# A decoder kernel: lower masks by an add, picks for pairs of tiles, block maxima kept as fp16

## The chip, the cores and the metric

The kernel runs on one core of one Trainium2 chip. The metric is the device time of one execution in microseconds (us), the median of several. TensorE multiplies matrices, VectorE (DVE in the rows), ScalarE (ACT) and GpSimd (POOL) work on tiles of 128 partitions, SyncE (SP) issues the DMAs. Each engine runs its own instructions in order and waits on semaphores for the others.

## What is computed

Two decoder layers on x of shape (2, 512, 256). The part that the change touches is the first layer's cross attention: 16 heads of 16 channels in each of 2 batches, so 32 heads with 512 queries against 1024 keys. Of each row of the softmax only the 64 largest values are kept and rescaled:

```python
soft = jax.nn.softmax(scores, axis=-1)          # scores: 512 x 1024 for each of 32 heads
vals, idx = jax.lax.top_k(soft, 64)
hard = zeros_like(soft).at[..., idx].set(vals)
hard / (hard.sum(axis=-1, keepdims=True) + 1e-09)   # then times the values
```

Before and after it stand linear attention, feed-forward blocks and the second layer. The change renames a few semaphores there and nothing else.

## The kernel before, in words

The cross attention ("stage b") runs a pipeline over heads; a head's 512 queries are four tiles k = 0 to 3 of 128 rows. In the slot of head s, four heads are in work: the scores of head s+1 are multiplied and copied out (`b_scores`, `b_copy`), the pivots of head s are found on VectorE, head s-1 ("one") is picked, head s-2 ("two") is turned, weighted and attended, head s-3 ("three") is written out. The order on each engine is written out by hand in a function `b_slot` for each engine; four slots are one pass of a hardware loop.

The pivot. VectorE takes the 8 largest of each of 16 blocks of 64 scores (`b_block`, L1454, MAX8 into `b_cand`, f32), subtracts a mean while casting to fp16 (L1494), merges the lists in a network of maxima and minima (L1502 to L1512, 15 steps, L1516) and so gets a value near the 57th largest of each row; its negative goes to `b_npiv` (L1527), which releases semaphore b_pivot. One block maximum of the next head's tile 0 is put into each of the first 16 gaps of this chain (`fill`).

The pick. With the pivot, ScalarE counts the scores above it (`b_sign`, L1035), and GpSimd writes a mask of large numbers (`b_above_of`, L1258). TensorE multiplies the scores again and adds the mask (`b_below`, L571 then L590), so that VectorE finds the next 8 scores below the pivot in PSUM (L1469, MAX8 over 1024). `b_least` then takes the one of nine candidates that is the 64th largest (L1467 a mask by the count, L1472 the pick): it waits for `b_below` and for the count of its tile, and does all three operations tile by tile. GpSimd writes the mask of what is not selected (`b_unsel_of`, L1267).

The rest. `b_turn` multiplies the scores a third time, transposed, with shift and mask (L611, L612, L614; eight per head), ScalarE takes the exponential (`b_weights`, L1052), `b_attend` multiplies with the values (L624, eight key tiles in 16 instructions), ScalarE copies the result (`b_out_row`, L1058), `b_back` transposes it (L634), `b_output` divides (L1534 to L1537). `b_total` (L1044) sums the exponentials of all scores, `b_shifts` and `b_shift_row` (L599, L1063) lay out each row's maximum.

The orders that matter. TensorE, for k = 0 to 3: (`b_back` at k = 2), `b_below` k, two `b_turn`, and for k = 1, 2, 3 `b_scores` k-1; then `b_shifts`, `b_scores` 3, all of `b_attend`. ScalarE, for each k: sign k, weights 2k, total k-1, weights 2k+1, copy k-1, and at k = 1, last, `b_out_row`; then total 3, shift row, copy 3. GpSimd: `b_values` (L1273), above 0, above 1, unsel 0, above 2, unsel 1, above 3, unsel 2, unsel 3, log (L1279). VectorE: blocks 1, blocks 2, least 0, blocks 3 and so on, least 1, least 2, output, least 3, then the pivots. A score buffer is free for the copy of head s+1 once `b_unsel` and `b_total` of head s-1 have read it. At the end of the stage a check of all picks (L1597 to L1612) sets a flag; where it is set, the whole attention is done again by a plain method of MAX8 and MATCH_REPLACE.

The two GpSimd masks differ in one operator:

```python
# above, L1258: scalar b_npiv, then STEEP = 2.0 ** 100
nc.gpsimd.tensor_scalar(above_top[:, k % 2, :], b_x[...], b_npiv[...], STEEP, ALU.add, ALU.mult)
# unsel, L1267: scalar b_ext column 10, the pick
nc.gpsimd.tensor_scalar(unsel_top[...], b_x[...], b_ext[:, j % 2, k, 10:11], -STEEP, ALU.subtract, ALU.mult)
```

## Time and profile before

| | us |
|---|---|
| median of 3 runs (1741.25 to 1747.95) | 1743.4 |
| the profiled execution | 1746.0 |
| its span in the trace | 1744.2 |
| busy in the span: PE / DVE / ACT / POOL | 1336.2 / 1129.9 / 845.9 / 672.6 |
| mean granted TensorE clock, share of 2.4 GHz | 0.81 |

Stage b's heads run from about 185 us to 1296 us of the span. A timeline row reads: start in us, duration in us, engine, line, operation, output and input tiles, count of merged instructions, and in brackets how long the engine sat idle before it and which instruction ended that. Where several instructions are merged, the duration is from the first's start to the last's end. A L590 or L571 row of two instructions is one `b_below` half or one tile of scores; rows L611, L612 and four of L614 are one `b_turn`.

### The profile page before, as it was taken

Reading aid. Unit: us, or ns where it says so; the run is one execution under the profiler, and the core shown is the slowest. Engines: PE = TensorE matmul, PEld = TensorE weight load, DVE = VectorE, ACT = ScalarE, POOL = GpSimd, SP = SyncE. Lnnn points to the kernel's source line nnn. Section 1 sums busy time; section 2 is a strip of 40 time slices with the busy share of each in tenths; the row PEclk is TensorE's granted clock in tenths of the full one; section 3 lists DMA queues with packets and bytes.
Section 4 is the critical chain, followed back from the end, with each engine's and each line's share of the span. In section 5 each row is a group of like instructions: output and inputs, shape, how many; then the busy total and the mean of one; then the engine's idle time right before and its main releaser. Section 6 shows DMA issues by size and latency. Waiting matters only on the chain.

```text
span 1744.2 us, 22328 instructions
## 1 busy us (share of the span) xinstructions
PE 1336.2 (77%) x5296; PEld 574.6 (33%) x5296; DVE 1129.9 (65%) x5369; ACT 845.9 (48%) x1540; POOL 672.6 (39%) x343
## 2 busy tenths in 40 slices
PE   6794378777777877787778777787863679999987
PEld 2451022222222222222222223222221345555664
DVE  4536877776786677767676676677527755553645
ACT  5324356454655555555455545545421247776241
POOL 0300766565655555655565556555610100000000
PEclk9796578877887788778777787888776889999978
DMA  7014000000000000000000000000000031110001
GB/s 277 0 52 144 1 10 13 15 10 10 14 14 10 9 18 10 9 9 18 10 9 9 17 12 9 10 19 1 1 11 9 1 98 45 44 44 18 1 1 49
DMA packets 34513, 46.25 MB, mean 27 GB/s; under 512 B 5187, under 2 KB 27253, under 8 KB 33653
## 3 DMA queue, kind: packets, MB, share of 16 engines
q1 hardware_dynamic: 34420, 45.32, 7.9%
q14 instruction: 71, 0.57, 0.1%
q8 instruction: 22, 0.36, 0.1%
HBM read 36.39 MB, written 8.91 MB: 26 GB/s over the span
## 4 chain that ended last, share of the span: by engine, by line
PE 46%; DVE 32%; ACT 9%; issue 8%; POOL 2%; DMA 1%; SPq 1%; ACTq 0%; DVEq 0%; POOLq 0%; another core or an unknown queue 0%
PE wide L571 5%; DVE work L1454 5%; DVE work L1512 5%; PE wide L495 4%; PE wide L614 4%; DVE work L1511 4%; PE wide L612 4%; PE bank L801 4%; PE wide L590 4%; PE wide L611 3%; PE bank L634 3%; PE wide L488 3%; DVE work L1469 3%; ACT work L1028 3%; PE wide L791 2%
## 5 line engine op out<-in xcount | busy, mean ns | idle before, releaser
L1267 POOL TENSOR_SCALAR work<-work 128x1024 uint8<-128x1024 f32 x128 | 474.4, 3706 | 202.5 <-DVE work L1472 186.0
L1454 DVE MAX8 work<-work 128x8 f32<-128x64 f32 x2048 | 315.8, 218 | 8.3 <-ACT work L1028 8.3
L571 PE MATMUL wide<-work,w_conv2T 128*128 128x512 bf16 x512 | 204.4, 503 | 92.7 <-ACT work L1028 62.7
L1035 ACT ACTIVATE sq<-work 128x1024 bf16<-128x1024 f32 x128 | 146.1, 1141 | 236.6 <-DVE work L1527 236.6
L1467 DVE TENSOR_SCALAR work<-below,work 128x9 f32<-128x9 f32 x128 | 36.0, 281 | 259.7 <-PE wide L590 140.1
L590 PE MATMUL wide<-w_qkvT,halved 128*128 128x512 bf16 x256 | 114.6, 543 | 115.7 <-POOL w_qkvT L1258 115.7
L1258 POOL TENSOR_SCALAR w_qkvT<-work 128x1024 uint8<-128x1024 f32 x128 | 143.4, 1121 | 73.6 <-DVE work L1527 64.7
L1469 DVE MAX8 work<-wide 128x8 f32<-128x1024 f32 x128 | 156.6, 1223 | 0.0
L1028 ACT ACTIVATE work<-wide 128x1024 f32<-128x1024 f32 x128 | 131.1, 1024 | 50.8 <-POOL work L1267 28.5
L1044 ACT ACTIVATE w_qkvT<-work 128x1024 bf16<-128x1024 f32 x128 | 146.8, 1147 | 0.0
L1052 ACT ACTIVATE xin<-wide 128x512 f32<-128x512 f32 x128 | 76.0, 594 | 136.9 <-PE wide L614 136.9
L1052 ACT ACTIVATE yT<-wide 128x512 f32<-128x512 f32 x128 | 76.0, 594 | 128.3 <-PE wide L614 128.3
L624 PE MATMUL bank<-yT,work 128*17 128x512 f32 x256 | 130.2, 656 | 0.0
L611 PE MATMUL wide<-w_conv2T,work 128*128 128x512 bf16 x256 | 128.5, 502 | 0.0
L614 PE MATMUL wide<-halved,work 128*128 128x128 bf16 x1024 | 123.5, 256 | 0.0
L612 PE MATMUL wide<-sq,ones_bf 3*128 3x512 bf16 x256 | 121.2, 474 | 0.0
L624 PE MATMUL bank<-xin,work 128*17 128x512 f32 x256 | 115.1, 592 | 0.0
L634 PE MATMUL bank<-ident,w_projT 17*128 17x17 f32 x256 | 56.3, 356 | 68.4 <-ACT w_projT L1058 68.4
L1512 DVE TENSOR_TENSOR work<-work 128x256 f16<-128x256 f16 x384 | 107.8, 281 | 0.0
L1511 DVE TENSOR_TENSOR work<-work 128x256 f16<-128x256 f16 x384 | 104.1, 271 | 1.5
L614 PEld LDWEIGHTS wide<-halved,work 128*128 128x128 bf16 x1024 | 69.8, 110 | 79.9 <-issue 79.9
L571 PEld LDWEIGHTS wide<-work,w_conv2T 128*128 128x128 bf16 x512 | 43.1, 113 | 154.3 <-ACT work L1028 72.5
(293 smaller groups left out, 2026.7 us busy)
## 6 DMA issues: line engine op xcount, KB each, us to landing
work<-bk_dram SPq DMA_DIRECT2D x64, 96.0 KB
bk_dram<-work SPq DMA_DIRECT2D x8, 384.0 KB, 5.7
w_conv2T<-bq_dram SPq DMA_DIRECT2D x64, 48.0 KB
work<-dq_dram SPq DMA_DIRECT2D x64, 48.0 KB
work<-dk_dram SPq DMA_DIRECT2D x64, 48.0 KB
vB<-in_ctxV SPq DMA_DIRECT2D x1, 2176.0 KB, 8.8
ctxT<-in_ctxT SPq DMA_DIRECT2D x1, 2048.0 KB, 17.8
work<-bk_dram SPq DMA_DIRECT2D x32, 64.0 KB
```

Source lines behind the costliest of these rows:

```text
L571: return nc.tensor.matmul(dst[:, 512 * hh:512 * hh + 512], b_q[:, j, k * P:(k + 1) * P], b_k[:, j, 512 * hh:512 * hh + 512], start=True, s ...
L590: last = nc.tensor.matmul(wide[1][:, 512 * hh:512 * hh + 512], halved[:], b_above[:, k % 2, 512 * hh:512 * hh + 512], start=False, stop=True)
L611: nc.tensor.matmul(ps, b_k[:, j, kt * P:(kt + 1) * P], b_q[:, j, :], start=True, stop=False)
L612: nc.tensor.matmul(ps, ones_bf[0:3, :], b_shiftT[0:3, j % 2, :], start=False, stop=False)
L614: last = nc.tensor.matmul(ps[:, k * P:(k + 1) * P], b_unsel[:, j % 2 * 4 + k, kt * P:(kt + 1) * P], halved[:], start=False, stop=(k == TB ...
L624: last = nc.tensor.matmul(bank[0][0:V1, :], b_vh[:, j % 2, kt * V1:(kt + 1) * V1], b_probs(kt), start=(kt == 0), stop=(kt == CTB - 1))
L1028: nc.scalar.activation(b_x[:, j % 2 * 4 + k, :], wide[0][:], ACT.Copy).then_inc(sem("b_s_copied"), 1)
L1267: nc.gpsimd.tensor_scalar(unsel_top[:, j % 2 * 4 + k, :], b_x[:, j % 2 * 4 + k, :], b_ext[:, j % 2, k, 10:11], -STEEP, ALU.subtract, ALU.m ...
L1454: return nc.vector.max(b_cand[:, j % 2, :, blk * TB + k], runs[:, :, blk, :])
L1469: next8 = stepped(nc.vector.max(b_ext[:, h, k, 1:9], wide[1][:]))
L1511: nc.vector.tensor_tensor(dst[:, :, 0], src[:, :, 0], src[:, :, 1], ALU.max)
L1512: steps(nc.vector.tensor_tensor(dst[:, :, 1], src[:, :, 0], src[:, :, 1], ALU.min))
```

## The change

What it does, in stage b:

- Lower masks by an add: `b_least` leaves the negative of the pick in `b_ext` column 10, and `b_unsel_of` adds it where it subtracted the pick.
- Picks for pairs: the MAX8 over 1024 becomes a function of its own, `b_next8`, one per tile, which waits for `b_below` alone. `b_least` runs once for two tiles, after `b_next8` of both and the counts of both, with three operations on 2 x 9 columns; it releases both tiles. `b_below` of the next tile waits for `b_next8` instead of `b_least`.
- Block maxima as fp16: `b_cand` is fp16, MAX8 writes it so, and the network reads it as it is. The mean and its six small operations and the cast fall away. The pivot is the merged value times 0.9994 (or 1.0006 for a negative one), its negative is written and released straight away. The negative maximum is kept in a new column 11 of `b_ext`, and the shift has two parts where it had three.
- Orders: on TensorE scores 0 and 1 stand behind the turns of k = 1 and k = 3, scores 2 and 3 behind the shifts, with four attends after each. On ScalarE `b_out_row` stands at k = 0 behind the first weights, copies 0 and 1 at k = 2 and 3, copies 2 and 3 at the end. On GpSimd `b_values` stands behind above 0 and above 1.
- The final check reads the sign accordingly (one more operation on 1152 columns) and tests the new column.

```diff
-        b_cand = b.take(2, 8, NLIST * TB)
+        b_cand = b.take(2, 8, NLIST * TB, dt=F16)
@@ TensorE
-                wait(pe, "b_least", i * 16 + (4 * j + k))
+                wait(pe, "b_next8", i * 16 + (4 * j + k))
...
-                    if more and k >= 1:
-                        b_scores(*nxt, k - 1)
+                    if more and k % 2:
+                        b_scores(*nxt, k // 2)
                 if one:
                     b_shifts(*one)
-                if more:
-                    b_scores(*nxt, 3)
-                if two:
-                    for kt in range(CTB):
-                        b_attend(*two, kt)
+                for k in range(2, TB):
+                    if more:
+                        b_scores(*nxt, k)
+                    if two:
+                        for kt in range(4 * k - 8, 4 * k - 4):
+                            b_attend(*two, kt)
@@ ScalarE
                         b_weights(*two, 2 * k)
+                    if three and k == 0:
+                        b_out_row(*three)
...
-                    if more and k >= 1:
-                        b_copy(*nxt, k - 1)
-                    if three and k == 1:
-                        b_out_row(*three)
+                    if more and k >= 2:
+                        b_copy(*nxt, k - 2)
...
                 if more:
+                    b_copy(*nxt, 2)
                     b_copy(*nxt, 3)
@@ GpSimd
-                                        -STEEP, ALU.subtract, ALU.mult).then_inc(sem("b_unsel"), 1)
+                                        -STEEP, ALU.add, ALU.mult).then_inc(sem("b_unsel"), 1)
...
-                b_values(head)
                 b_above_of(head, 0)
                 b_above_of(head, 1)
+                b_values(head)
@@ VectorE
+            def b_next8(i, j, k):
+                dve.wait_ge(sem("b_below"), i * 16 + (4 * j + k + 1))
+                gate(1)
+                nc.vector.max(b_ext[:, j % 2, k, 1:9], wide[1][:]).then_inc(sem("b_next8"), 1)
+            def b_least(i, j, u):
+                n, ext = 4 * j + 2 * u, b_ext[:, j % 2, 2 * u:2 * u + 2]
+                dve.wait_ge(sem("b_signs"), i * 16 + (n + 2))
+                skip = stepped(nc.vector.tensor_tensor(b_skip[:, u], below[:].unsqueeze(1).broadcast_to([P, 2, 9]),
+                                                       ext[:, :, 9:10].broadcast_to([P, 2, 9]), ALU.is_gt))
                 after(skip)
+                dve.wait_ge(sem("b_next8"), i * 16 + (n + 2))
+                after(stepped(nc.vector.scalar_tensor_tensor(out=b_pick[:, u], in0=b_skip[:, u], scalar=-MARK,
+                                                             in1=ext[:, :, 0:9], op0=ALU.mult, op1=ALU.subtract)))
+                nc.vector.tensor_reduce(ext[:, :, 10], b_pick[:, u], AX.X, ALU.min).then_inc(sem("b_least"), 2)
...
+                steps(nc.vector.tensor_reduce(b_max, cand[:, 0].rearrange("p l t -> p t l"), AX.X, ALU.max))
+                nc.vector.tensor_scalar(ext[:, :, 11], b_max, -1.0, None, ALU.mult)
+                steps(nc.vector.tensor_scalar(b_shift[:, h, :, 0], b_max, -1.0, None, ALU.mult))
+                nc.vector.tensor_tensor(b_shift[:, h, :, 1], ext[:, :, 11], b_shift[:, h, :, 0],
+                                        ALU.subtract).then_inc(sem("b_shift"), 1)
...
+                steps(nc.vector.tensor_reduce(b_q57, both.rearrange("p e t -> p t e"), AX.X, ALU.max))
+                nc.vector.tensor_scalar(b_d57[:, 0, :], b_q57, -1.0006, None, ALU.mult)
+                steps(nc.vector.tensor_scalar(b_d57[:, 1, :], b_q57, 1.0006, None, ALU.mult))
+                nc.vector.scalar_tensor_tensor(out=b_npiv[:, h, :], in0=b_q57, scalar=-0.9994, in1=b_d57[:, 0, :],
+                                               op0=ALU.mult, op1=ALU.max).then_inc(sem("b_pivot"), 1)
...
                     if one and k >= 1:
-                        b_least(*one, k - 1)
+                        b_next8(*one, k - 1)
+                    if one and k == 2:
+                        b_least(*one, 0)
+                if one:
+                    b_next8(*one, 3)
                 if three:
                     b_output(*three)
                 if one:
-                    b_least(*one, 3)
+                    b_least(*one, 1)
```

## Rows read from the trace of the kernel before

**Rows 1.** The page's part 4: the chain that ended last, shares of the span.

```profile
PE 46%; DVE 32%; ACT 9%; issue 8%; POOL 2%; DMA 1%; SPq 1%; ACTq 0%; DVEq 0%; POOLq 0%; another core or an unknown queue 0%
```

**Rows 2.** Timeline of POOL: the pair of upper masks that begins a head, five heads.

```profile
184.94 2.34 POOL L1258 TENSOR_SCALAR w_qkvT<-work 128x1024 uint8<-128x1024 f32 x2 [0.59 <-DVE work L1527]
...
691.63 2.33 POOL L1258 TENSOR_SCALAR w_qkvT<-work 128x1024 uint8<-128x1024 f32 x2 [2.29 <-DVE work L1527]
729.39 2.33 POOL L1258 TENSOR_SCALAR w_qkvT<-work 128x1024 uint8<-128x1024 f32 x2 [1.43 <-DVE work L1527]
763.22 2.33 POOL L1258 TENSOR_SCALAR w_qkvT<-work 128x1024 uint8<-128x1024 f32 x2 [1.25 <-DVE work L1527]
...
1245.79 2.33 POOL L1258 TENSOR_SCALAR w_qkvT<-work 128x1024 uint8<-128x1024 f32 x2 [3.87 <-DVE work L1527]
```

**Rows 3.** The chain of waits at a loop's turn: start, us, what.

```profile
691.52 2.86 issue
```

**Rows 4.** The page's part 5 (busy, mean ns | idle before): GpSimd's two masks.

```profile
L1267 POOL TENSOR_SCALAR work<-work 128x1024 uint8<-128x1024 f32 x128 | 474.4, 3706 | 202.5 <-DVE work L1472 186.0
L1258 POOL TENSOR_SCALAR w_qkvT<-work 128x1024 uint8<-128x1024 f32 x128 | 143.4, 1121 | 73.6 <-DVE work L1527 64.7
```

**Rows 5.** Timeline of PE, one slot: below, turns, back, scores, attends.

```profile
730.57 0.60 PE L590 MATMUL wide<-w_qkvT,halved 128*128 128x512 bf16 x2 [2.44 <-POOL w_qkvT L1258]
...
739.87 1.88 PE L634 MATMUL bank<-ident,w_projT 17*128 17x17 f32 x8 [2.37 <-ACT w_projT L1058]
...
742.51 1.06 PE L590 MATMUL wide<-w_qkvT,halved 128*128 128x512 bf16 x2
743.37 0.63 PE L611 MATMUL wide<-w_conv2T,work 128*128 128x512 bf16 x1
...
744.87 0.63 PE L611 MATMUL wide<-w_conv2T,work 128*128 128x512 bf16 x1
...
746.86 0.59 PE L590 MATMUL wide<-w_qkvT,halved 128*128 128x512 bf16 x2
747.29 0.38 PE L611 MATMUL wide<-w_conv2T,work 128*128 128x512 bf16 x1
...
748.15 0.38 PE L611 MATMUL wide<-w_conv2T,work 128*128 128x512 bf16 x1
...
752.43 1.03 PE L571 MATMUL wide<-work,w_conv2T 128*128 128x512 bf16 x2 [2.15 <-ACT work L1028]
...
761.51 0.61 PE L571 MATMUL wide<-work,w_conv2T 128*128 128x512 bf16 x2
```

**Rows 6.** Timeline of ACT, the same slot: weights 4, the count's end, copy 2.

```profile
745.11 0.60 ACT L1052 ACTIVATE xin<-wide 128x512 f32<-128x512 f32 x1 [4.17 <-PE wide L614]
...
749.16 0.21 ACT L1035 ACTIVATION_READ_ACCUMULATOR sq<-work 128x1 f32 x1
...
751.33 1.04 ACT L1028 ACTIVATE work<-wide 128x1024 f32<-128x1024 f32 x1
```

**Rows 7.** Timeline of DVE, the same slot, then its pivots.

```profile
729.38 2.12 DVE L1454 MAX8 work<-work 128x8 f32<-128x64 f32 x16
...
743.75 1.22 DVE L1469 MAX8 work<-wide 128x8 f32<-128x1024 f32 x1
...
749.47 0.23 DVE L1467 TENSOR_SCALAR work<-below,work 128x9 f32<-128x9 f32 x1 [3.37 <-ACT sq L1035]
...
751.27 0.26 DVE L1487 TENSOR_REDUCE work<-work 128x4 f32<-128x64 f32 x1
...
753.38 0.27 DVE L1502 TENSOR_TENSOR work<-work 128x256 f16<-128x256 f16 x1
...
761.32 0.28 DVE L1516 TENSOR_TENSOR work<-work 128x232 f16<-128x232 f16 x1
...
762.95 0.17 DVE L1527 TENSOR_SCALAR work<-work 128x4 f32<-128x4 f32 x1
```

**Rows 8.** Line L1489 alone: duration in ns, min/median/max.

```profile
L1489 DVE TENSOR_SCALAR work<-work x32: 158/611/782, 168.8 to 1234.2; 128x4 f32<-128x4 f32 x32
```

**Rows 9.** Timeline of DVE: the first operation of the final check.

```profile
1296.56 1.36 DVE L1597 TENSOR_TENSOR work<-work 128x1152 f32<-128x1152 f32 x1
```

More of the change, by code:

```diff
@@ L35 @@
 RANK = K_TOP - 7
-LOG = TB * 11
+LOG = TB * 12
 V1 = DH + 1
@@ L598, in b_shifts @@
                 for k in range(TB):
-                    last = nc.tensor.transpose(half(2, 0).bitcast(BF16)[0:3, k * P:(k + 1) * P],
-                                               b_shift[:, j % 2, k, 0:3], ident_bf[:])
+                    last = nc.tensor.transpose(half(2, 0).bitcast(BF16)[0:2, k * P:(k + 1) * P],
+                                               b_shift[:, j % 2, k, 0:2], ident_bf[:])
                 last.then_inc(sem("b_shift_tr"), 1)
@@ L1020, in _ @@
                 act.wait_ge(sem("b_rest"), g + 1)
-                nc.scalar.activation(b_part[:, g % 4, 1, :], b_rest[:, g % 2, :], ACT.Copy).then_inc(sem("b_part2"), 1)
+                nc.scalar.activation(b_part[:, g % 4, 1, :], b_rest[:, g % 2, :], ACT.Copy).then_inc(sem("part2"), 1)
             def b_copy(i, j, k):
@@ L1062, in b_shift_row @@
                 act.wait_ge(sem("b_shift_tr"), i * 4 + (j + 1))
-                nc.scalar.activation(b_shiftT[0:3, j % 2, :], half(2, 0).bitcast(BF16)[0:3, 0:S],
+                nc.scalar.activation(b_shiftT[0:2, j % 2, :], half(2, 0).bitcast(BF16)[0:2, 0:S],
                                      ACT.Copy).then_inc(sem("b_shiftT"), 1)
@@ L1460, in b_blocks @@
                 return stepped(ins)
-            def b_least(i, j, k):
-                h, n = j % 2, 4 * j + k
-                dve.wait_ge(sem("b_below"), i * 16 + (n + 1))
-                dve.wait_ge(sem("b_signs"), i * 16 + (n + 1))
-                skip = stepped(nc.vector.tensor_scalar(b_skip[:, k % 2, :], below[:], b_ext[:, h, k, 9:10], MARK,
-                                                       ALU.is_gt, ALU.mult))
-                next8 = stepped(nc.vector.max(b_ext[:, h, k, 1:9], wide[1][:]))
+            def b_next8(i, j, k):
[7 more added lines that the diff above has]
+                                                       ext[:, :, 9:10].broadcast_to([P, 2, 9]), ALU.is_gt))
                 after(skip)
-                after(next8)
-                nc.vector.tensor_tensor_reduce(out=b_pick[:, k % 2, :], in0=b_skip[:, k % 2, :], in1=b_ext[:, h, k, 0:9],
-                                               scale=1.0, scalar=MARK, op0=ALU.add, op1=ALU.max,
-                                               accum_out=b_ext[:, h, k, 10:11]).then_inc(sem("b_least"), 1)
+                dve.wait_ge(sem("b_next8"), i * 16 + (n + 2))
+                after(stepped(nc.vector.scalar_tensor_tensor(out=b_pick[:, u], in0=b_skip[:, u], scalar=-MARK,
+                                                             in1=ext[:, :, 0:9], op0=ALU.mult, op1=ALU.subtract)))
+                nc.vector.tensor_reduce(ext[:, :, 10], b_pick[:, u], AX.X, ALU.min).then_inc(sem("b_least"), 2)
             def b_pivots(i, j, fill):
@@ L1516, in b_pivots @@
                 steps(nc.vector.tensor_tensor(both, last[:, 0:RANK + 1, 0, :], last[:, RANK::-1, 1, :], ALU.min))
-                nc.vector.scalar_tensor_tensor(out=b_t1[:, 1, :], in0=b_t0, scalar=1.0 - 2.0 ** -16, in1=b_t1[:, 0, :],
-                                               op0=ALU.mult, op1=ALU.min)
-                steps(nc.vector.tensor_reduce(b_q57, both.rearrange("p e t -> p t e"), AX.X, ALU.max))
-                nc.vector.tensor_tensor(b_left, b_neg[:, h, :], b_shift[:, h, :, 0], ALU.subtract)
-                steps(nc.vector.tensor_scalar(b_d57[:, 0, :], b_q57, 1.0006, None, ALU.mult))
-                nc.vector.tensor_copy(b_shift[:, h, :, 1], b_left)
-                steps(nc.vector.scalar_tensor_tensor(out=b_d57[:, 1, :], in0=b_q57, scalar=0.9994, in1=b_d57[:, 0, :],
-                                                     op0=ALU.mult, op1=ALU.min))
-                nc.vector.tensor_tensor(b_shift[:, h, :, 2], b_left, b_shift[:, h, :, 1], ALU.subtract).then_inc(sem("b_shift"), 1)
-                steps(nc.vector.tensor_tensor(b_ext[:, h, :, 0], b_d57[:, 1, :], b_t1[:, 1, :], ALU.add))
-                nc.vector.tensor_scalar(b_npiv[:, h, :], b_ext[:, h, :, 0], -1.0, None, ALU.mult).then_inc(sem("b_pivot"), 1)
+                steps(nc.vector.tensor_reduce(b_q57, both.rearrange("p e t -> p t e"), AX.X, ALU.max))
[3 more added lines that the diff above has]
+                                               op0=ALU.mult, op1=ALU.max).then_inc(sem("b_pivot"), 1)
+                nc.vector.scalar_tensor_tensor(out=ext[:, :, 0], in0=b_q57, scalar=0.9994, in1=b_d57[:, 1, :],
+                                               op0=ALU.mult, op1=ALU.min)
             def b_output(i, j):
@@ L1593, in _ @@
             dve.wait_ge(sem("b_unsel"), HEADS * (TB + 1))
-            log = b_log.rearrange("p (n a) -> p n a", a=11)
+            log = b_log.rearrange("p (n a) -> p n a", a=12)
             same = b_same.rearrange("p (n a) -> p n a", a=9)
-            link(nc.vector.tensor_tensor(same, log[:, :, 0:9], log[:, :, 10:11].broadcast_to([P, HEADS * TB, 9]), ALU.is_equal))
+            link(nc.vector.tensor_tensor(same, log[:, :, 0:9], log[:, :, 10:11].broadcast_to([P, HEADS * TB, 9]), ALU.add))
+            link(nc.vector.tensor_scalar(same, same, 0.0, None, ALU.is_equal))
             link(nc.vector.tensor_reduce(b_seen, same, AX.X, ALU.add))
```

55 lines of the change are left out of this document (22 added, 33 removed).

## The prediction

> **What bounds the kernel now.** I read the chain of waits first: TensorE and VectorE hold four fifths of it, GpSimd 2% [rows 1]. So no engine is the bound by its sum; a ring of waits through all of them is, once per head. The ring's length is read from the timeline of GpSimd, where each head begins with the pair of upper masks: the first pair starts at 184.94, the 32nd at 1245.79 [rows 2], 31 intervals in 1060.9 us. At a loop's turn (five times, every four heads) an interval is 37.8 (691.63 to 729.39), the others alike, with a stretch of 2.86 us in which VectorE waits for nothing that the trace shows [rows 2, 3]. The other 26 make 1060.9 - 5 x 37.7 = 872, so 33.55 on average; 33.83 in the slot that I follow [rows 2].
>
> In that slot TensorE stands still three times: 2.44 us before the first lower sum, for the upper mask, that is for the pivot; 2.37 before `b_back`, for ScalarE's `b_out_row`; 2.15 before the last scores, for a copy [rows 5]. After such gaps its rows are long: a `b_turn` takes 1.50 (743.37 to 744.87) and a half of `b_below` 0.86 where the clock is granted at 1.2 GHz, 0.86 (747.29 to 748.15) and 0.43 at 2.4 GHz [rows 5]. The slot's second half hangs on turn 4: ScalarE takes weights 4 at 745.11, then a total, weights 5, a copy and the count of tile 3, whose end at 749.37 starts VectorE's last pick, and only at 751.27 the pivots, which end at 763.12 [rows 6, 7].
>
> **The change, part by part.**
>
> *Lower masks.* 128 masks of 3706 ns become masks like the upper ones, 1121 ns, the same shape, types and scalar form, with add for subtract [rows 4]. That is 2.6 us of GpSimd each, 10.3 a head, but GpSimd mostly waits: alone it is worth little. It pays for the pairs: lower mask 0 now comes only after both tiles of pair 0 are picked, and upper mask 2 is queued behind it, and the second half of TensorE's slot behind that.
>
> *Pivots.* Before: 751.27 to 753.38 until the network, 7.94 in it (15 steps), 1.80 from L1516 (761.32) to the release at 763.12 [rows 7]. The network stays. The opening loses the mean's reduce and scaling and the cast, one step of three; I take 1.15 for 2.11. The end keeps the reduce and two of five steps; 1.25 for 1.80. So 1.5 less: 10.35 for 11.85. MAX8 with fp16 output no row shows. It reads as much as before, so no gain; an fp16 write of 256 columns takes 0.27 in all (L1502) [rows 7], so that of 8 adds at most some 0.03: between 0 and 2.1 x 0.2 = 0.4 per 16 blocks, two of them on the ring. I take 0.
>
> *Pick after the count.* Before, 749.47 to 751.27 = 1.80, of which the MAX8 is 1.22 [rows 7]. After, three operations on 18 columns remain, each near the 0.23 of the old 9-column one with its wait [rows 7]: 0.75 (0.5 to 1.0). VectorE does about as much in sum.
>
> *Orders.* `b_out_row` is in time, so the 2.37 go. Scores 2 move into TensorE's tail: 0.43 to 0.86 there. The second shift row less and the renamed semaphores cost and give nothing: they lie beside longer work. `b_values` behind two masks is 0.3 us that nobody waits for before the attends.
>
> **The ring after,** counted from the first lower sum (t = 0; TensorE comes from its attends without a gap, so at 2.4 GHz):
> - MAX8 of tile 0 starts 0.77 later and ends at 2.0. VectorE's blocks 2 take 2.12 [rows 7]: 4.1. Lower sum 1 is done by then (turns 0 and 1 until 2.15, products and sum until 3.2). Gate and MAX8 of tile 1: 5.45. Pick of pair 0: 6.1.
> - Lower mask 0 until 7.3, upper mask 2 until 8.5. TensorE meanwhile: turns 2 and 3 until 4.75, scores 0 until 5.2, `b_back` 1.88 [rows 5] until 7.1, products until 7.5. It waits 1 us; sum 2 starts at 8.55.
> - After that gap and the sparse `b_back` I take the long rows: sum 0.86, turn 4 and its drain 1.74 (743.37 to 745.11) [rows 5, 6]: weights 4 at 11.15. At 2.4 GHz it would be 10.05.
> - ScalarE as before, 4.26 to the count's end (749.37 - 745.11), 7.3 to the copy's [rows 6]: 15.4 and 18.45. Copy 1 now stands where copy 2 stood.
> - TensorE's tail from there: before, 9.08 from 752.43 to 761.51 for one tile of scores and 16 attend instructions [rows 5]; plus scores and products at 0.43 each: 9.95. Next first sum at 28.4.
> - VectorE's branch: 15.4 + 0.75 + 10.35 = 26.5, the mask 1.25: 27.75. So TensorE's tail is late by 0.6, and becomes the bound.
>
> The ring is 28.4, or 27.3 with the short rows after `b_back`, or 29.3 if the added scores and products run at 1.2 GHz too. At the loop's turn VectorE still loses about 3 of the 3.5; I take 31.5.
>
> **Sum.** 26 x (33.55 - 28.4) = 134; 5 x (37.7 - 31.5) = 31; the first pivot 1.5; the last slots, by two waits for `b_out_row`, some 3; the check costs one more operation of at most 1.36 [rows 9]. 168 us off the profiled execution's 1746.0 is 1578; the median of the runs is 2.6 lower, so 1575. With 27.3 it is 1541, with 29.3 1603.
>
> **A rule against it.** L1489, a TENSOR_SCALAR on four columns, takes 611 ns in the median and 158 at best [rows 8]; it runs just after a lower mask has started. The new opening has two such negations where lower masks 2 and 3 run. The Trainium skill, "SBUF — State Buffer", section "Who interferes with whom", says that VectorE and GpSimd share one port pair, as an exclusive lock for a whole instruction. By that rule each negation could wait out a mask. The row says otherwise: 0.45 of wait beside a mask of 3.7. My sum has 0.45 in the opening, as before; the full lock is a rival below.
>
> **The rivals.**
> - *The add is no faster.* GpSimd stays at 3.71 a mask; lower mask 0 ends at 9.9, upper mask 2 at 11.1, upper mask 3 behind lower mask 1 at 16.1, turn 7 at 20, copy 1 at 21.8, tail: 31.8. 26 x 1.75 + 5 x 2.5 + 3 = 61: 1685, 1682 against the median. Against it: the upper mask is the same instruction with add.
> - *The lock.* Two negations wait 1.12 each instead of 0.45 together: up to 1.8 on VectorE's branch, which has 0.6 to spare: 1.2 a head, 37 us: 1612.
> - *TensorE's tail in part at 1.2 GHz.* Waits of 1 us (before sum 2) and 2 us and more (before scores 2) remain; 8 to 12 of the 16 attends at 0.86 instead of the few now: 1.5 to 3.5 a head more, some 1650. For it: the tail begins behind a gap, and one more tile of scores stands in it.
> - *Slower: that tail wholly at 1.2 GHz.* The ring's place is the same. All 16 attends at 0.86 are 13.8, with two tiles of scores and the products 16.3 for 9.95: the ring is 34.8, and every head loses 1.2: 1780. It decides only from about the fifteenth slow attend on: with all fast the ring is 26.7, each slow one adds 0.43, the break is 33.55. Against it: today the second eight run short, after the same gap.
> - *The change doesn't pass its own check:* fp16 maxima round by up to 2^-11, 0.0005 of their size, and the pivot's margin is 0.0006 of it, so it stays below the 57th value, and seven more may lie between. If a row failed, the plain method would run: 128 tiles x 16 passes of a MAX8-like 1.22 [rows 7] are 2500 us more.
>
> **How the numbers follow.** Forecast 1575, with its own 1541 to 1603: 0.62; no faster add 0.05; the lock 0.08; tail partly slow 0.12; tail wholly slow 0.03; failed check 0.02; faster than 1541 (no long rows after `b_back`, the loop's turn hidden) 0.08. The range 1530 to 1650 leaves out the first and the last two bad cases, half of the partly slow tail and some of the fast one, under 2 in 10. A measurement of this kernel tells about 0.5% from no change. Faster by more than that: all but the slower cases and a few surprises, 0.93; within it 0.02; slower 0.05.
>
> **What would show it.** The lower mask's row at 1.1 us, not 3.7. Pairs of upper masks 28 us apart, 31 to 32 at a loop's turn. No wait of `b_back` for `b_out_row`, and a wait of about 1 us of the third lower sum for its upper mask. 10.4 us from the opening reduce to the pivot's release. The last products end after the pivot, so the first sum's wait for GpSimd is near nothing. If instead that wait stays at 2 us or more, the pivots or ScalarE's path are the bound and my tail is too long; if the wait before sum 2 is 3 us, the pairs cost more than the masks give.

## The result, and the profile of the kernel after

The kernel after takes 1593.5 us (median of 4, 1588.3 to 1596.6); the kernel before took 1743.5 beside it. The ratio is 0.913, with a 95% interval of 0.910 to 0.917. The forecast was 1575, and its range 1530 to 1650. The profiled execution took 1596.57 us, with a span of 1594.8.

First the page's part 4 (the chain that ended last, shares of the span) and one group of part 5 (busy us, mean ns of one, idle before), of after:

```profile
PE 43%; DVE 37%; issue 8%; POOL 5%; ACT 4%; DMA 2%; SPq 1%; DVEq 0%; POOLq 0%; ACTq 0%; another core or an unknown queue 0%
```

```profile
L1265 POOL TENSOR_SCALAR work<-work 128x1024 uint8<-128x1024 f32 x128 | 143.4, 1120 | 340.4 <-DVE work L1476 324.6
```

The lower mask (L1265) is down to 1120 ns from 3706, and is now as fast as the upper one [rows 4]. VectorE's share of the chain grew from 32 to 37%, TensorE's fell from 46 to 43 [rows 1].

The timeline of POOL of after gives the length of a head: the pairs of upper masks that begin heads, to be read against [rows 2].

```profile
184.34 2.34 POOL L1256 TENSOR_SCALAR w_qkvT<-work 128x1024 uint8<-128x1024 f32 x2 [0.41 <-DVE work L1519]
...
683.78 2.33 POOL L1256 TENSOR_SCALAR w_qkvT<-work 128x1024 uint8<-128x1024 f32 x2 [8.65 <-DVE work L1519]
...
711.97 2.33 POOL L1256 TENSOR_SCALAR w_qkvT<-work 128x1024 uint8<-128x1024 f32 x2 [8.65 <-DVE work L1519]
...
740.80 2.33 POOL L1256 TENSOR_SCALAR w_qkvT<-work 128x1024 uint8<-128x1024 f32 x2 [8.65 <-DVE work L1519]
...
775.24 2.33 POOL L1256 TENSOR_SCALAR w_qkvT<-work 128x1024 uint8<-128x1024 f32 x2 [8.65 <-DVE work L1519]
...
1090.84 2.33 POOL L1256 TENSOR_SCALAR w_qkvT<-work 128x1024 uint8<-128x1024 f32 x2 [8.64 <-DVE work L1519]
```

From 184.34 to 1090.84 are 31 intervals in 906.5 us, where before they took 1060.9 [rows 2]. The five at a loop's turn take 34.1, 30.6, 34.7, 34.4 (740.80 to 775.24) and 30.6, together 164.4; the other 26 are 28.54 on average. 28.19 (683.78 to 711.97) and 28.83 (711.97 to 740.80) are two of them, and I follow the first. Here is TensorE in it:

```profile
684.96 0.60 PE L586 MATMUL wide<-w_qkvT,halved 128*128 128x512 bf16 x2
...
690.27 1.06 PE L630 MATMUL bank<-ident,w_projT 17*128 17x17 f32 x8
...
693.42 0.60 PE L586 MATMUL wide<-w_qkvT,halved 128*128 128x512 bf16 x2 [1.55 <-POOL w_qkvT L1256]
...
702.25 0.60 PE L567 MATMUL wide<-work,w_conv2T 128*128 128x512 bf16 x2 [1.63 <-ACT work L1025]
...
710.40 0.60 PE L567 MATMUL wide<-work,w_conv2T 128*128 128x512 bf16 x2
713.15 0.61 PE L586 MATMUL wide<-w_qkvT,halved 128*128 128x512 bf16 x2 [2.14 <-POOL w_qkvT L1256]
```

The two slots as stretches (length, busy us and instructions of PE, PEld, DVE, ACT and POOL, then the granted clock, 0.94 and 0.76, the DMA share and GB/s):

```profile
683.78:711.97 28.19, 23.71 (x102) 7.74 (x102) 23.82 (x125) 17.96 (x31) 9.63 (x10) 0.94 0.05 14
711.97:740.80 28.83, 24.93 (x94) 8.28 (x97) 23.77 (x123) 18.15 (x30) 9.62 (x10) 0.76 0.04 14
```

`b_back` (L630) waits for nothing any more, where it waited 2.37 [rows 5]. The third lower sum (693.42), which from here on is called sum 2 as in the prediction, waits 1.55 for its upper mask; the next head's first sum (713.15) waits 2.14, and scores 2 wait 1.63. Over the 31 slots the next first sum waits 1.75 us or more in 16 and at most 0.14 in 15. On ScalarE, weights 4 begin at 694.93 and the count of tile 3 ends at 699.18:

```profile
694.93 0.60 ACT L1049 ACTIVATE xin<-wide 128x512 f32<-128x512 f32 x1 [2.51 <-PE wide L610]
...
698.97 0.21 ACT L1032 ACTIVATION_READ_ACCUMULATOR sq<-work 128x1 f32 x1
```

And VectorE, from the last MAX8 to the end of the pivots, with GpSimd's lower masks 2 and 3 (POOL) beside it:

```profile
698.05 1.22 DVE L1464 MAX8 work<-wide 128x8 f32<-128x1024 f32 x1
...
699.82 0.17 DVE L1470 TENSOR_TENSOR work<-below,work 128x18 f32<-128x18 f32 x1
...
700.57 0.21 DVE L1490 TENSOR_REDUCE work<-work 128x4 f32<-128x64 f16 x1
...
700.84 0.88 DVE L1491 TENSOR_SCALAR work<-work 128x4 f32<-128x4 f32 x1
...
701.89 1.14 DVE L1501 TENSOR_TENSOR work<-work 128x256 f16<-128x256 f16 x1
...
711.71 0.16 DVE L1519 SCALAR_TENSOR_TENSOR work<-work 128x4 f32<-128x4 f32 x1
```

```profile
700.57 2.33 POOL L1265 TENSOR_SCALAR work<-work 128x1024 uint8<-128x1024 f32 x2 [4.78 <-DVE work L1476]
```

The two masks run from 700.57 to 702.90. The negation L1491 on four columns takes 0.88 and ends at 701.72, as the first mask ends; the network's first step, 0.27 when nothing is beside it, takes 1.14 and ends at 703.03, after the second. So the pivots take 11.3 (700.57 to 711.87), not 10.35. 31 of the 32 heads have such a pair of rows.

### The profile page after: what moved, and what is told of

It reads as the page before. It is cut to its first block, busy times and chain, and to the rows that moved or that the text cites. A ratio compares the mean times of both kernels' runs of the same rounds, so it can differ in the third digit from the quotient of the medians.

```text
span 1594.8 us, 21848 instructions
## 1 busy us (share of the span) xinstructions
PE 1266.1 (79%) x5229; PEld 538.2 (34%) x5296; DVE 1106.3 (69%) x5083; ACT 839.2 (53%) x1540; POOL 342.3 (21%) x343
## 4 chain that ended last, share of the span: by engine, by line
PE 43%; DVE 37%; issue 8%; POOL 5%; ACT 4%; DMA 2%; SPq 1%; DVEq 0%; POOLq 0%; ACTq 0%; another core or an unknown queue 0%
DVE work L1452 10%; PE wide L491 5%; PE bank L798 5%; PE bank L620 4%; DVE work L1464 4%; DVE work L1511 4%; PE wide L567 4%; PE wide L586 4%; PE wide L484 3%; DVE work L1510 3%; PE wide L610 3%; PE wide L608 3%; POOL w_qkvT L1256 2%; PE wide L788 2%; DVE work L1501 2%
## 5 line engine op out<-in xcount | busy, mean ns | idle before, releaser
L1452 DVE MAX8 work<-work 128x8 f16<-128x64 f32 x2048 | 328.5, 241 | 8.5 <-ACT work L1025 8.5
L567 PE MATMUL wide<-work,w_conv2T 128*128 128x512 bf16 x510 | 182.9, 447 | 84.1 <-ACT work L1025 57.2
L1265 POOL TENSOR_SCALAR work<-work 128x1024 uint8<-128x1024 f32 x128 | 143.4, 1120 | 340.4 <-DVE work L1476 324.6
L1316 DVE COPY gate_out<-w_abs 128x1 f32<-128x1 f32 x320 | 48.1, 150 | 228.4 <-PE wide L586 140.8
L586 PE MATMUL wide<-w_qkvT,halved 128*128 128x512 bf16 x227 | 90.5, 478 | 98.6 <-POOL w_qkvT L1256 95.7
L620 PE MATMUL bank<-yT,work 128*17 128x512 f32 x256 | 142.6, 709 | 0.0
L608 PE MATMUL wide<-sq,ones_bf 2*128 2x512 bf16 x256 | 114.0, 445 | 6.6 <-issue 3.4
L610 PE MATMUL wide<-halved,work 128*128 128x128 bf16 x1024 | 116.5, 245 | 0.0
L607 PE MATMUL wide<-w_conv2T,work 128*128 128x512 bf16 x224 | 101.4, 453 | 0.0
L798 PE MATMUL bank<-work 128*17 128x512 f32 (+3 forms) x256 | 76.6, 443 | 0.8 <-ACT work L1160 0.8
```

What stands on the lines that cost most here:

```text
L567: return nc.tensor.matmul(dst[:, 512 * hh:512 * hh + 512], b_q[:, j, k * P:(k + 1) * P], b_k[:, j, 512 * hh:512 * hh + 512], start=True, s ...
L586: last = nc.tensor.matmul(wide[1][:, 512 * hh:512 * hh + 512], halved[:], b_above[:, k % 2, 512 * hh:512 * hh + 512], start=False, stop=True)
L608: nc.tensor.matmul(ps, ones_bf[0:2, :], b_shiftT[0:2, j % 2, :], start=False, stop=False)
L610: last = nc.tensor.matmul(ps[:, k * P:(k + 1) * P], b_unsel[:, j % 2 * 4 + k, kt * P:(kt + 1) * P], halved[:], start=False, stop=(k == TB ...
L620: last = nc.tensor.matmul(bank[0][0:V1, :], b_vh[:, j % 2, kt * V1:(kt + 1) * V1], b_probs(kt), start=(kt == 0), stop=(kt == CTB - 1))
L798: last = nc.tensor.matmul(bank[0][0:V1, kt * P:S], d_vh[:, j % 2, kt * V1:(kt + 1) * V1], d_pT[:, kt, kt * P:S], start=(kt == 0), stop=(kt ...
```

## The experiments

All ratios are against the kernel before, timed on the same chip; all intervals are at 95%. No run here leaves out any of the computation. The first four undo one part or do one part alone. The new places of the scores, the copies and `b_values` were not undone by themselves, so what they are worth stays open.

**Lower masks by an add, alone** (on the kernel before; each pick needs one more negation for it):

```diff
-                                        -STEEP, ALU.subtract, ALU.mult).then_inc(sem("b_unsel"), 1)
+                                        -STEEP, ALU.add, ALU.mult).then_inc(sem("b_unsel"), 1)
...
+                nc.vector.tensor_scalar(b_ext[:, h, k, 10:11], b_last64[:, k % 2:k % 2 + 1], -1.0, None,
+                                        ALU.mult).then_inc(sem("b_least"), 1)
```

> The kernel before with the lower masks by an add and nothing else (VectorE negates each pick with one more operation on one column, which the lower mask and the end of the slot wait for). Theory: GpSimd's masks are not on the ring of waits, so 128 masks at 1.12 instead of 3.71 give little: the head stays at 33.5 to 34 us, the time between 1730 and 1755 (0 to -10 us for the copy that waited for the last lower mask, up to +8 for the negation). Rival: the masks set the ring, 2.6 us a head or more: 1660 or less. On the shared port: if a fast mask blocks VectorE for its whole length, the four-column TENSOR_SCALAR that opens the pivots (0.61 in the kernel before) is longer beside the fast mask than beside the slow one, about 0.8 to 1.0; if the cost follows the mask's length, it is shorter.

Measured: 1755.1, ratio 1.008 (1.005 to 1.011). So 330 us less of work on GpSimd (128 x 2.59) brings nothing in the old order. Where the 0.8% is lost was not found: in the profiled executions the 31 intervals between heads take 1057.9 here and 1060.8 before. The opening's negation ends 1.14 to 1.15 after the fast mask began, that is with the mask, but takes 0.65 in the median, hardly more than the 0.61 beside the slow one; the expectation had 0.8 to 1.0 for that case.

**The kernel after with the slow masks** (subtract put back, signs turned):

```diff
-                                        -STEEP, ALU.add, ALU.mult).then_inc(sem("b_unsel"), 1)
+                                        -STEEP, ALU.subtract, ALU.mult).then_inc(sem("b_unsel"), 1)
```

> The changed kernel with the lower masks by a subtract again (the pick keeps its sign); pairs, fp16 maxima and orders stay. Theory: the pairs put the lower masks on the ring, upper masks 2 and 3 stand behind lower masks 0 and 1, so the ring is 31.5 to 32 us and the time about 1680 (1660 to 1700). Third lower sum waits for its upper mask some 4 us instead of 1.5. Rival: GpSimd has slack enough, or the other parts carry the gain alone: 1590 to 1610. On the shared port: the first four-column TENSOR_SCALAR of the pivots and the first merge, 0.86 and 1.14 beside two fast masks in the changed kernel, fall below 0.7 and 0.4 beside slow ones if the slow form leaves the port free for part of its time; they rise to 3 us and more if a mask holds the port from start to end.

Measured: 1713.2, ratio 0.981 (0.978 to 0.985), above the 1660 to 1700 of the theory. The add that was worth nothing alone is worth 120 us in the new order. The timelines of POOL, PE and DVE in one head:

```profile
714.33 2.33 POOL L1256 TENSOR_SCALAR w_qkvT<-work 128x1024 uint8<-128x1024 f32 x2 [3.57 <-DVE work L1519]
...
735.22 7.50 POOL L1265 TENSOR_SCALAR work<-work 128x1024 uint8<-128x1024 f32 x2 [3.72 <-DVE work L1476]
...
746.58 2.33 POOL L1256 TENSOR_SCALAR w_qkvT<-work 128x1024 uint8<-128x1024 f32 x2 [3.58 <-DVE work L1519]
```

```profile
726.55 1.03 PE L586 MATMUL wide<-w_qkvT,halved 128*128 128x512 bf16 x2 [4.09 <-POOL w_qkvT L1256]
```

```profile
735.46 0.90 DVE L1491 TENSOR_SCALAR work<-work 128x4 f32<-128x4 f32 x1
...
736.54 0.28 DVE L1501 TENSOR_TENSOR work<-work 128x256 f16<-128x256 f16 x1
...
739.20 1.07 DVE L1510 TENSOR_TENSOR work<-work 128x256 f16<-128x256 f16 x1
```

The head takes 32.25. Sum 2 (726.55) waits 4.09 for its upper mask, which stands behind a slow lower one, as the theory had it. The two masks now take 7.50, yet hold VectorE no longer than the fast ones do: L1491 ends 1.14 after the first mask began, L1501 runs free, and a step of the network is held again only when the second mask begins, at about 739.0.

**fp16 maxima and the shorter pivots, alone** (on the kernel before: its orders, its picks tile by tile, its slow masks):

```diff
-        b_cand = b.take(2, 8, NLIST * TB)
+        b_cand = b.take(2, 8, NLIST * TB, dt=F16)
...
+                steps(nc.vector.tensor_reduce(b_max, cand[:, 0].rearrange("p l t -> p t l"), AX.X, ALU.max))
+                nc.vector.tensor_scalar(ext[:, :, 11], b_max, -1.0, None, ALU.mult)
```

> The kernel before with the fp16 block maxima, the shorter pivots and the two-part shift alone; slow masks, picks tile by tile and the old orders stay. Theory: the pivots end at TensorE's longest wait (2.4 us before the first lower sum), so what they lose shows nearly whole: 11.85 to some 10.4 to 10.8 us, 1.0 to 1.5 us a head, the time 1698 to 1715. Rival: the cover of TensorE's tail is thinner than its wait says and at most a third shows: 1730 or more.

Measured: 1660.1, ratio 0.951 (0.948 to 0.955): 85 us, about twice what was expected (1698 to 1715). The timelines of POOL, PE and DVE, and last the row of PE of the kernel before that answers to the one at 717.88:

```profile
713.58 2.33 POOL L1254 TENSOR_SCALAR w_qkvT<-work 128x1024 uint8<-128x1024 f32 x2 [0.84 <-DVE work L1513]
...
744.07 2.33 POOL L1254 TENSOR_SCALAR w_qkvT<-work 128x1024 uint8<-128x1024 f32 x2 [0.83 <-DVE work L1513]
```

```profile
714.76 0.60 PE L586 MATMUL wide<-w_qkvT,halved 128*128 128x512 bf16 x2 [1.95 <-POOL w_qkvT L1254]
...
717.88 0.59 PE L586 MATMUL wide<-w_qkvT,halved 128*128 128x512 bf16 x2
```

```profile
703.56 0.62 DVE L1485 TENSOR_SCALAR work<-work 128x4 f32<-128x4 f32 x1
```

```profile
734.24 1.06 PE L590 MATMUL wide<-w_qkvT,halved 128*128 128x512 bf16 x2
```

The pivots are 10.41 long (703.07 to 713.48), as forecast, 1.44 less than before; but the head is 30.49, some 3 less. TensorE waits 1.95 before the first sum instead of 2.44 [rows 5], and the second sum behind that takes 0.59 (717.88) where it took 1.06 (734.24): the clock stays at 2.4 GHz up to 724.4. So it is in the other heads: in the kernel before the second sum was long in all 28 heads (of the last 30) whose first sum had waited 2.2 us or more and short in the two that had waited 1.1 to 1.2; here, with waits of 1.1 to 2.1, it is long in one of 30. The other 1.6 of the some 3 us go with these shorter rows; that they are the whole of it was not shown by itself. The negation is held 0.62, to 1.14 after the mask at 703.04 began.

**`b_out_row` back at its old place** (the end of ScalarE's second quarter of a slot, on the kernel after):

```diff
-                    if three and k == 0:
-                        b_out_row(*three)
...
+                    if three and k == 1:
+                        b_out_row(*three)
```

> The changed kernel with ScalarE's copy of the attended row back at the end of k = 1. Theory: the third lower sum waits for the pair's masks anyway (1.55 us in the changed kernel), so a b_back that comes 1.3 to 1.6 us later is hidden by that wait: 0 to 0.5 us a head, the time 1590 to 1612. Rival: the 2.37 us wait of the kernel before was removed by this step alone and comes back in full: 1660 and more.

Measured: 1650.4, ratio 0.946 (0.942 to 0.949): 57 us slower than the kernel after. The theory fell. TensorE:

```profile
705.20 0.61 PE L586 MATMUL wide<-w_qkvT,halved 128*128 128x512 bf16 x2 [1.74 <-POOL w_qkvT L1256]
...
712.04 1.70 PE L630 MATMUL bank<-ident,w_projT 17*128 17x17 f32 x8 [1.47 <-ACT w_projT L1055]
713.67 1.03 PE L567 MATMUL wide<-work,w_conv2T 128*128 128x512 bf16 x2
714.50 1.06 PE L586 MATMUL wide<-w_qkvT,halved 128*128 128x512 bf16 x2
```

The wait of 1.47 before `b_back` does take the place of sum 2's wait, as the theory had it: sum 2 comes 9.30 after the first sum (705.20 to 714.50), against 8.46 in the kernel after. What the theory missed is that `b_back`, the products and sum 2 then have long rows (1.70 for 1.06, 1.03 for 0.60, 1.06 for 0.60): the clock falls to 1.2 GHz at 712.3, just after the wait, and stays there until 729.3.

**Picks tile by tile in the kernel after.** The rest of the change is kept; each tile's pick follows its MAX8, so lower mask 0 comes after the first tile again.

```diff
-                    if one and k == 2:
-                        b_least(*one, 0)
+                    if one and k >= 1:
+                        b_least(*one, k - 1)
```

> The changed kernel with its picks tile by tile again (the three operations on 9 columns after each MAX8 over 1024; four times a head where the pairs need two). Theory A, the pair's wait is what costs: lower mask 0 and upper mask 2 start before tile 1 is picked, the third lower sum no longer waits 1.55 us, and only lower mask 3 falls into the opening of the pivots, which is then about 0.9 shorter. 1.5 to 2.4 us a head: 1520 to 1548. Theory B, the pairs are a gain by themselves: VectorE runs back to back in the slot's first half and gets two times 0.55 us more there: 1594 to 1630.

Measured: 1513.8, ratio 0.864 (0.860 to 0.869). It is 80 us faster than the kernel after, and faster than theory A's 1520 to 1548: the pairs don't pay, they cost. POOL, DVE and PE of one head:

```profile
670.63 2.34 POOL L1256 TENSOR_SCALAR w_qkvT<-work 128x1024 uint8<-128x1024 f32 x2 [9.15 <-DVE work L1519]
...
685.54 1.12 POOL L1265 TENSOR_SCALAR work<-work 128x1024 uint8<-128x1024 f32 x1 [2.15 <-DVE work L1476]
...
696.11 2.34 POOL L1256 TENSOR_SCALAR w_qkvT<-work 128x1024 uint8<-128x1024 f32 x2 [9.15 <-DVE work L1519]
```

```profile
685.83 0.87 DVE L1491 TENSOR_SCALAR work<-work 128x4 f32<-128x4 f32 x1
...
686.89 0.28 DVE L1501 TENSOR_TENSOR work<-work 128x256 f16<-128x256 f16 x1
```

```profile
672.40 0.59 PE L586 MATMUL wide<-w_qkvT,halved 128*128 128x512 bf16 x2
...
687.92 0.61 PE L567 MATMUL wide<-work,w_conv2T 128*128 128x512 bf16 x2 [2.15 <-ACT work L1025]
```

The head takes 25.48. Only lower mask 3 meets the pivots' opening, since mask 2 went early, and L1501 is free at 0.28. Neither sum 2 nor the next first sum waits for GpSimd: in 29 of 31 slots the first sum follows TensorE's tail without a gap (672.40), where the earliest that the mask allows is 1.18 after the pair began (671.81). So TensorE is the later branch here, by 0.5 to 0.9 in most slots. What is left is 2.15 before scores 2.

**Upper masks ahead of the lower ones,** with the pairs kept, and the same with the attended output behind the last pick:

```diff
                 for k in range(TB):
                     b_unsel_of(head, k)
-                    if k < 2:
-                        b_above_of(head, k + 2)
```

> The changed kernel with upper masks 2 and 3 ahead of lower mask 0 on GpSimd; nothing else moves. Theory A: the third lower sum's 1.55 us wait for its upper mask is only the queue on GpSimd; without it TensorE goes on at 2.4 GHz, 1.2 to 2.2 us a head: 1527 to 1558. The opening of the pivots stays at about 2.2 to 2.4, with the two long rows. Rival: VectorE's and ScalarE's chain in the slot's second half takes the place of the wait (the last count, output, last pick): 1580 to 1597.

> As the run with the upper masks first, and VectorE does the output's three operations behind the last pick, not ahead of it. Theory: the last pick comes up to 0.65 us earlier where the count is done by then, so 0.2 to 0.6 us a head less than the run with the upper masks first: 1515 to 1550. Rival: the last pick waits for the count anyway: no difference between the two.

Measured: 1545.7, ratio 0.885 (0.881 to 0.888), and 1542.5, 0.882 (0.879 to 0.885). So of the 80 us that the pairs cost, 48 go with the upper masks' place in GpSimd's queue alone. Between these two there is no clear difference, as the rival of the second had it. In the first, L1491's median stays 881 ns; in the second it is 190, but the network's first step is still held in 30 of 32 heads.

**Both: single picks, upper masks first, output late.**

> Picks tile by tile, upper masks first and the output behind the last pick together. Theory A: lower mask 2 runs while VectorE waits for the last lower sum, only lower mask 3 meets the opening of the pivots (opening 1.2 to 1.5 for 2.2 to 2.4; one long row, not two), and no upper mask waits for a pick: 2.2 to 3.2 us a head less than the changed kernel: 1495 to 1525. Theory B: VectorE's two more picks eat it: 1540 and more.

Measured: 1508.2, ratio 0.864 (0.859 to 0.870), the same as single picks alone. So the two ways don't add up. In this kernel the opening mostly runs free of masks (L1491's median is 155 ns), and a good head is still 25.5: the first sum follows TensorE's tail without a gap in 29 of 31 slots here too, so VectorE's hold is no longer on the path.

**Single picks with the slow masks,** first in the old order of masks, then with the upper masks first and the output late:

```diff
-                                        -STEEP, ALU.add, ALU.mult).then_inc(sem("b_unsel"), 1)
+                                        -STEEP, ALU.subtract, ALU.mult).then_inc(sem("b_unsel"), 1)
```

> The kernel after with single picks (as e4_singles) and the lower masks back on subtract, 3.7 us each. Theory (the add pays wherever an upper mask is queued behind a lower one): in e4_singles lower mask 0 starts at 674.97 and upper mask 2 ends at 677.3; with 3.71 it ends at 679.9, later than the 679.11 at which sum 2 starts there; lower mask 1 ends at 683.6, upper mask 3 at 684.8, 2.6 us later than sum 3's 682.21. So a head is 2.6 to 3.2 longer, 28.1 to 28.7, and the whole takes 1580 to 1620, about as long as the kernel after. Rival (GpSimd waits most of the time anyway, so the slow masks hide as they did in the kernel before): 1510 to 1530.

Measured: 1583.1, ratio 0.910 (0.905 to 0.914). The theory held: sums 2 and 3 wait for upper masks that stand behind slow lower ones (PE):

```profile
689.14 0.60 PE L586 MATMUL wide<-w_qkvT,halved 128*128 128x512 bf16 x2 [0.74 <-POOL w_qkvT L1256]
...
694.15 0.60 PE L586 MATMUL wide<-w_qkvT,halved 128*128 128x512 bf16 x2 [2.25 <-POOL w_qkvT L1256]
```

> e10_upper_first_singles with the lower masks back on subtract: no upper mask is queued behind a lower one, the four slow masks run one after another from the first pick on, about 675 to 690 in e4_singles' slot, and the turns need them only in the next slot. Theory (a mask's length counts only through what is queued behind it): the same as e10_upper_first_singles within 1%, 1500 to 1525, with two of VectorE's operations held some 0.9 us when masks 2 and 3 start, one more than before. Rival (slow masks cost by themselves, by holding VectorE's two-input operations for their whole length, or by making the turns late): 1560 to 1620.

Measured: 1558.5, ratio 0.896 (0.894 to 0.898): 50 us slower than with fast masks, so the theory fell, and just under the rival's 1560 to 1620. A head's good interval is 26.3, 0.8 more than 25.5. But the mean of the 31 is 28.0, 1.1 more than with fast masks: in 19 of them the next first sum waits for the pivot, up to 2.9 but for the second and the last head (in 2 of 31, those two, with fast masks), so the pivots are now often the later branch. The four masks run without a gap through picks and opening, and VectorE meets more of them (DVE; the masks on POOL begin at 642.99, 646.79, 650.59 and 654.39):

```profile
650.98 0.74 DVE L1470 TENSOR_TENSOR work<-below,work 128x9 f32<-128x9 f32 x1 [0.39 <-ACT sq L1032]
...
653.41 0.91 DVE L1491 TENSOR_SCALAR work<-work 128x4 f32<-128x4 f32 x1
```

The pick L1470 ends at 651.72, 1.13 after the mask began; L1491 at 654.32, as that mask ends. How much of the 50 us is this hold was not measured by itself.

**TensorE's tail in another order** (on the single picks): two attends, scores 2, three attends, scores 3, three attends, to fill the 2.15 us.

```diff
-                for k in range(2, TB):
-                    if more:
-                        b_scores(*nxt, k)
-                    if two:
-                        for kt in range(4 * k - 8, 4 * k - 4):
-                            b_attend(*two, kt)
+                for kt in range(CTB):
+                    if more and kt in (2, 5):
+                        b_scores(*nxt, 2 + kt // 5)
+                    if two:
+                        b_attend(*two, kt)
```

> e4_singles with TensorE's tail in another order: attends 0 and 1, scores 2, attends 2 to 4, scores 3, attends 5 to 7, instead of scores 2, four attends, scores 3, four attends, so that the wait of 2.15 us for copy 1 before scores 2 is filled. Theory A (VectorE's chain of picks and pivots is the bound already: its pivots end at 696.0 in that slot, the next upper mask at 697.2, TensorE's last attend at 697.4): at most 0.3 us a head to gain, 1500 to 1520. Theory B (TensorE's tail binds, with the clock after the wait): 1 to 2 us a head, 1450 to 1485. Rival (scores 3 come too late for the copy that VectorE's blocks wait for at the start of the next slot): slower than e4_singles, 1530 or more.

Measured: 1533.8, ratio 0.883 (0.879 to 0.886): 20 us slower than the single picks, as the rival had it in number, but not by its reason, since no block waits for a copy in the head that I read (line numbers are one lower here). TensorE's waits, in us, times and longest, first of the single picks, then of this kernel, and two rows of this kernel's timeline of PE:

```profile
PE wide L567 <- ACT work L1025: 72.2, 38, 2.1
...
PE wide L586 <- POOL w_qkvT L1256: 27.4, 3, 15.0
```

```profile
PE wide L586 <- POOL w_qkvT L1255: 95.1, 32, 15.0
...
PE wide L567 <- ACT work L1024: 20.2, 34, 1.5
```

```profile
675.27 0.60 PE L586 MATMUL wide<-w_qkvT,halved 128*128 128x512 bf16 x2 [2.32 <-POOL w_qkvT L1255]
...
678.73 1.06 PE L586 MATMUL wide<-w_qkvT,halved 128*128 128x512 bf16 x2
```

The wait for copies fell by 52 us and the wait of the first sum for the pivot rose by 68. With single picks VectorE's branch was only 0.5 to 0.9 earlier than TensorE's, so more than that could not be gained, as theory A had it (it allowed 0.3); the rest of the wait only moved, from the tail, where attends follow, to the first sum, behind which the chain through VectorE begins: there the second sum takes 1.06 for 0.59 in some heads. Good heads are 24.9 (0.5 less), others 26.5 and 27.9.

## Why the prediction held, step by step

The forecast took 168 us off the profiled execution, and 149.4 came off (1746.0 - 1596.57). The 18.6 are, rounded: the loop's turns 6.9 (164.4 instead of 5 x 31.5), the 26 other heads 3.6 (28.54 instead of 28.4), the first pivot 0.9, the last slots 0.5, and 6.8 in later stages that the change doesn't touch (the final check got 1.27 longer, of the 1.36 allowed). That last part is no effect that I can tie to the change: from the final check's first row to the end the profiled executions of these kernels took 447.6 (before) to 455.7 (after), with 448.5 for fp16 alone and 449.9 for single picks with the upper masks first.

*The ring of 28.4 came out at 28.54, but as two errors that cancel.* In the slot followed, on the forecast's own scale (first sum at 0): sum 2 at 8.46 (8.55 forecast). Then I had put rows at 1.2 GHz directly behind that wait: weights 4 at 11.15. They came at 9.97, and the count ended at 14.2, not 15.4; the granted clock fell only from 694.9 on and had come back by 698.3. TensorE's tail then ended at 26.0 instead of 28.4. Against that VectorE's branch was under-priced: the last pick stands behind the MAX8 of tile 3 and the attended output, and ended 1.3 after the count, not 0.75; and the pivots took 11.3, not 10.35. So the next first sum came at 28.19 by VectorE, and TensorE stood 2.14 before it. The prediction named that row as the sign that its tail was too long, and so it was: in such a slot VectorE binds, not TensorE. In the slot from 711.97 on, which begins with that wait, the granted clock is 0.76 (0.94 in the slot before), TensorE's rows are long from 722.2 on, and its tail is late by 0.4. So the tail, which the prediction had as the bound, was so in about half of the 31 slots, and VectorE in the 16 with a wait of 1.75 or more; that the mean came within 0.14 of the forecast is luck.

*The term that was mis-sized is the pivots' opening:* 1.15 forecast, about 2.1 measured (the 11.3 less the 9.2 that network and end were given). I carried over 0.45 of wait from L1489 [rows 8]. But in the kernel before 30 of 31 held negations end 1.12 to 1.14 us after the lower mask began: the 0.45 was the rest of that time. In the kernel after the opening starts with the mask, a second mask follows, and both holds are paid, the negation's and that of the network's first step. This is the rival "the lock", about half as large: 0.95 more on VectorE's branch where the rival had up to 1.8. The Trainium skill, "SBUF — State Buffer", section "Who interferes with whom", was right in that a mask holds VectorE out, and I should have given it more than 0.08. The single-pick kernels show how little it bound there: with one mask in the opening a good head is 25.5, and with nearly none it is no shorter. The share of the hold in the 80 us of the pairs was not measured by itself; with masks reordered and the hold kept, 48 of them went, and what the other 32 are is open.

*Lower masks alone "worth little":* right, the ratio is 1.008. *It pays for the pairs:* right in that the order needs it, 120 us between subtract and add. The rival "the add is no faster" had 1682 for that; it measured 1713, with a head of 32.25 for my 31.8.

*The pairs.* I took the wait of 1 us before sum 2 as the price of an order that otherwise gained. It is 1.55, and with the lower masks, picks and opening that it pushes together it costs 80 us: my forecast never asked what the same change gives without the pairs. So the forecast's gain is right as a sum, and holds a part that loses.

*`b_out_row`, "the 2.37 go":* right, and worth 57 us even where a wait of 1.5 stands right behind. In the expectation of that run I made the error that the prediction had avoided: a wait was counted in its length, without the slow rows behind it.

*The loop's turn:* I let VectorE lose 3 us and gave TensorE the rest of the new ring. In the chain of after the stall is still there ("issue", time in which VectorE waits for nothing that the trace shows), and behind it TensorE runs at 1.2 GHz from 746.1 to 763.2:

```profile
740.69 2.71 issue
```

Three of the five turns take 34.4 on average, the others 30.6; why those two are shorter was not tried.

*fp16 output of MAX8 at no cost:* right for a run of blocks: 16 take 2.14, before 2.12 [rows 7], though one alone takes 241 ns in the mean, before 218. *TensorE's tail partly at 1.2 GHz,* the rival at 1650: it occurs in slots like the one from 711.97 on (the first eight attend rows take 5.10 there and 3.61 in the slot before) but costs 0.6 a head there, because VectorE's branch is nearly as long. *Tail wholly slow* and *failed check* did not occur.

## What to carry to other kernels

When two engines' branches end within a microsecond or two of each other, a part has no worth of its own, only one in a given order (here the same add was worth nothing in the old order, 120 us with the pairs, and 70 and 50 us with single picks): so price every branch with its queues and holds, and ask for each part what the rest would give without it. Before a step is batched to save instructions, look who waits for its first result: the pair's pick kept GpSimd's masks and TensorE's sums waiting for the second tile, and the fastest kernels of this study, at 0.864 of the time before, are the two that have the change with its picks tile by tile and fast masks in either order. And a wait on TensorE is priced with the rows behind it, which here often ran at 1.2 GHz.

## What the runs showed of the hardware

**Subtract against add on GpSimd.** The same TENSOR_SCALAR on 128x1024 (uint8 from f32) takes 3706 ns with subtract and multiply and 1120 with add and multiply.

**How long a mask keeps VectorE out.** A mask of 1.12 us holds VectorE's TENSOR_SCALAR and two-input operations until it ends. The Trainium skill, in the section named above, has VectorE and GpSimd share a port pair under a lock that is exclusive for a whole instruction, and for the fast masks the trace agrees: all 31 held negations of the kernel after end 1.14 to 1.15 us after the mask began. For a mask of 3.71 us it does not: with subtract put back, all 31 held negations end 1.12 to 1.14 after the mask began, 2.6 us ahead of its end, and fp16 steps of the network run at their usual pace through the rest. But a slow mask holds a second time, near its end, and then TENSOR_SCALARs alone. In the four runs in which some came at that time (before, fp16 alone, and the two with single picks and slow masks) 76 TENSOR_SCALARs that began 2.7 to 3.4 us into a slow mask ended with it (653.41 above is one), while of those that began 1.3 to 2.7 us into one, over 100, none was held. Two-input operations that began in that last microsecond ran at their usual pace. MAX8 was seen held only behind a held negation, which was ahead of it on VectorE, and the maximum over the blocks not at all.

**The clock.** Behind waits of 1.5 to 2.3 us the sums that followed at once still ran at 2.4 GHz (693.42 and 713.15 of the kernel after, 675.27 of the kernel with the other tail). Behind two of these waits the granted clock then fell to 1.2 GHz: at 694.9 behind the sum at 693.42, and at 676.8 behind that at 675.27. Behind others it did not: it stayed at 2.4 through the attends behind 702.25 (a wait of 1.63), and through turns 0 to 3 behind 713.15 (2.14); there it fell at 722.2, behind the next wait of 1.55. What sets these places apart was not found. In the kernel with fp16 maxima alone half a microsecond less of one wait (2.44 to 1.95) went with heads 3.0 shorter on average (33.55 to 30.56), 1.6 more than the shortened pivots explain.
